# One of eight batches of a shared feed-forward moved behind the expert blocks, with the expert weights split over seven batches

## What was changed

Batches 0 to 6 stay in the shared stage; batch 7 (`LAST`) runs on TensorE from just before the last block's down matmuls, its input reloaded into a residual buffer. Its rows go to `res_dram` without the shared part, the blocks add to them, and they are loaded back (`r_last`) once all adds have landed; the other seven eighths are copied to the output while VectorE adds the shared part of the last batch, which is then stored to the output directly. The 64 pieces of expert weights are spread over 56 steps, and both low halves are made on VectorE; GpSimd issues its 64 scatters with nothing between. The loops over batches are unrolled.

```diff
+        def pieces_at(b, f):
+            s = b * NF + f
+            total, steps = E * 2 * PIECES, LAST * NF
+            return [(n // (2 * PIECES), n // PIECES % 2, n % PIECES)
+                    for n in range(total * s // steps, total * (s + 1) // steps)]
...
@@ SyncE
-            store_x2(B - 1)
+            sp.wait_ge(x2_ready, at(LAST, NT, NT))
+            sp.dma_start(rows(res_dram[0:N, :], LAST), res[:]).then_inc(x2_stored, 16)
...
+            store_batch(LAST - 2)
+            sp.wait_ge(res_stored[1], 16 * (LAST // 2))
+            sp.dma_start(xt_last.rearrange("p k t -> p (k t)"), xt_dram[LAST]).then_inc(xt_loaded[1], 16)
...
             sp.wait_ge(added, 16 * MT * BLOCKS)
-            sp.dma_start(out.rearrange("b t c -> (b t) c"), res_dram[0:N, :]).then_inc(out_stored, 16)
-            sp.wait_ge(out_stored, 16)
+            sp.dma_start(r_last[:], batch_rows(res_dram, LAST)).then_inc(r_last_loaded, 16)
+            sp.dma_start(out[0:LAST].rearrange("b t c -> (b t) c"), res_dram[0:LAST * T, :]).then_inc(out_stored, 16)
+            sp.wait_ge(res_ready, B)
+            sp.dma_start(out[LAST].rearrange("(i p) c -> p i c", p=P), r_last[:]).then_inc(out_stored, 16)
+            sp.wait_ge(out_stored, 32)
@@ VectorE
+            def split(e, w, c):
+                dve.wait_ge(w_hi_done, at(e, 2 * PIECES, (2 + w) * PIECES + c + 1))
                 q = slice(c * SPLIT, (c + 1) * SPLIT)
+                nc.vector.tensor_tensor(weights[:, w, 1, e, q], stage[:, w, q], weights[:, w, 0, e, q],
+                                        ALU.subtract).then_inc((w_lo_done, w_lo_down_done)[w], 1)
...
+            def low_and_split(b, f):
+                low(b, f)
+                for e, w, c in pieces_at(b, f):
+                    split(e, w, c)
...
-            low(0, 0)
+            low_and_split(0, 0)
             choose(0)
-            low(0, 1)
+            low_and_split(0, 1)
             set_aside()
             choose(1)
...
+            low(LAST, 0)
+            low(LAST, 1)
             block_out(BLOCKS - 1, 0, BLOCKS - 2)
+            for f in range(2, NF):
+                low(LAST, f)
+            residual_last()
@@ ScalarE
+            for b in range(LAST):
                 for f in range(NF):
+                    hidden_out(b, f)
+                    for e, w, c in pieces_at(b, f):
+                        high(e, w, c)
...
+            for f in range(NF):
+                hidden_out(LAST, f)
@@ GpSimd
-            for b in range(2, B):
-                for c in range(PIECES):
-                    split_up(b, c)
-                    scatter_to(FIRST + EACH * (b - 2) + (c + 1 if c < PIECES - 1 else EACH))
+            for t in range(B * NT):
+                for n in range(2):
+                    scatter(t, n)
@@ TensorE
+            for f in range(LAG):
+                hidden_shared(LAST, f)
             block_down(BLOCKS - 1, expert(BLOCKS - 1), 0)
+            for f in range(LAG, NF):
+                hidden_shared(LAST, f)
+                out_shared(LAST, f - LAG)
+            for f in range(NF - LAG, NF):
+                out_shared(LAST, f)
```

More of the change, by code:

```diff
@@ L182, in decoder_kernel @@
         r_in = carve_2([P, 2, NT, C], F32)
+        xt_last = r_in[:, 1].rearrange("p i c -> p (i c)").bitcast(F16).rearrange("p (k t) -> p k t", k=2 * KC)
         s_gelu = carve_2([P, 2, T], F32)
@@ L215, in decoder_kernel @@
         m_gelu = carve_3([P, 2, 2, MB], F32)
+        r_last = m_gelu.rearrange("p q z t -> p (q z t)").rearrange("p (i c) -> p i c", i=NT)
         m_hi = carve_3([P, NF, MB], F16)
@@ L240, in decoder_kernel @@
         res_ready = sem("res_ready")
+        r_last_loaded = sem("r_last_loaded")
         res_stored = [sem("res_stored_0"), sem("res_stored_1")]
@@ L361, in decoder_kernel @@
         OUT_BANKS = (2, 4)
+        LAST = B - 1
+        def pieces_at(b, f):
[3 more added lines that the diff above has]
+                    for n in range(total * s // steps, total * (s + 1) // steps)]
         block = ctx.enter_context(nc.Block())
@@ L474, in _, with batch_rows, load_r @@
             sp.dma_start(sbd[:], A["sbd"]).then_inc(bias_in, 16)
-            def load_r(b, u):
-                sp.dma_start(r_in[:, u], x2_dram.rearrange("(b i p) c -> b p i c", p=P, i=NT)[bass.ds(b, 1)].rearrange("o p i c -> (o p) i c")
-                             ).then_inc(r_loaded[u], 16)
+            def batch_rows(t, b):
+                return t[b * T:(b + 1) * T, :].rearrange("(i p) c -> p i c", p=P)
+            def load_r(b):
+                u = b % 2
+                if b >= 2:
+                    sp.wait_ge(res_stored[u], 16 * (b // 2))
+                sp.dma_start(r_in[:, u], batch_rows(x2_dram, b)).then_inc(r_loaded[u], 16)
             def load_up(e):
@@ L483, in load_up, with load_down @@
                 sp.wait_ge(w_lo_done, at(e, PIECES, 2 * PIECES))
-                sp.sem_inc(passed, 1)
-                sp.dma_start(stage[:, 0, :], A["wu"][bass.ds(e, 1)].rearrange("o p n -> (o p) n")).then_inc(stage_in[0], 16)
-            def load_down(e, first=False):
+                sp.dma_start(stage[:, 0, :], A["wu"][e]).then_inc(stage_in[0], 16)
+            def load_down(e):
                 sp.wait_ge(w_hi_done, at(e, 2 * PIECES, 2 * PIECES))
-                if not first:
+                if e >= 1:
@@ L491, in load_down @@
                     sp.wait_ge(w_lo_down_done, at(e, PIECES, 0))
[L492 to L499, removed]
@@ L501, in next_xt @@
-            def next_xt(b, u):
-                sp.wait_ge(sh_done, at(b, NF, NF))
[L504 to L517, removed]
+                sp.dma_start(stage[:, 1, :], A["wd"][e]).then_inc(stage_in[1], 16)
@@ L518, in _, with store_batch, next_xt @@
+            def store_batch(b):
+                sp.wait_ge(res_ready, b + 1)
+                sp.dma_start(batch_rows(res_dram, b), r_in[:, b % 2]).then_inc(res_stored[b % 2], 16)
+            def next_xt(b):
+                sp.wait_ge(sh_done, at(b, NF, NF))
+                load_xt(b + 2, b % 2)
+            load_r(0)
             load_up(0)
-            load_down(0, True)
+            load_down(0)
             load_xt(1, 1)
-            load_r(1, 1)
+            load_r(1)
             load_up(1)
@@ L523, in _ @@
             load_down(1)
[L524 to L532, removed]
+            next_xt(0)
+            for b in (1, 2):
+                store_batch(b - 1)
+                load_up(b + 1)
+                load_r(b + 1)
+                load_down(b + 1)
+                next_xt(b)
@@ L534, in _ @@
+            load_up(4)
+            store_batch(2)
+            load_r(4)
+            load_down(4)
+            next_xt(3)
+            load_up(5)
+            store_batch(3)
+            load_down(5)
+            load_r(5)
+            load_up(6)
+            next_xt(4)
+            load_down(6)
+            store_batch(4)
+            load_r(6)
+            load_up(7)
+            load_down(7)
             sp.wait_ge(tokens_put, 16 * 2 * B * NT)
             sp.dma_start(slot_rows[:], slot_dram.rearrange("(r c) o -> r (c o)", c=P)).then_inc(slots_loaded, 16)
-            store_batch(B - 2, 0)
@@ L537, in _ @@
-            store_batch(B - 1, 1)
-            for u in range(2):
-                sp.wait_ge(res_stored[u], 16 * (B // 2))
+            store_batch(LAST - 2)
+            sp.wait_ge(res_stored[1], 16 * (LAST // 2))
+            sp.dma_start(xt_last.rearrange("p k t -> p (k t)"), xt_dram[LAST]).then_inc(xt_loaded[1], 16)
+            store_batch(LAST - 1)
+            sp.wait_ge(res_stored[0], 16 * (B // 2))
+            sp.wait_ge(x2_stored, 16 * B)
             sp.wait_ge(w_lo_done, PIECES * (E + 2))
@@ L928, in low, with residual, residual_last @@
                 nc.vector.tensor_tensor(s_lo[:, f % RING, :], s_gelu[:, f % 2, :], s_hi[:, f % RING, :], ALU.subtract).then_inc(s_lo_ready, 1)
-            def split_down(b, c):
-                dve.wait_ge(w_hi_done, at(b, 2 * PIECES, 3 * PIECES + c + 1))
+            def split(e, w, c):
+                dve.wait_ge(w_hi_done, at(e, 2 * PIECES, (2 + w) * PIECES + c + 1))
                 q = slice(c * SPLIT, (c + 1) * SPLIT)
[L934 to L940, removed]
+                nc.vector.tensor_tensor(weights[:, w, 1, e, q], stage[:, w, q], weights[:, w, 0, e, q],
+                                        ALU.subtract).then_inc((w_lo_done, w_lo_down_done)[w], 1)
+            def residual(b):
+                u = b % 2
+                dve.wait_ge(r_loaded[u], 16 * (b // 2 + 1))
+                dve.wait_ge(s_out_done, b + 1)
                 r = r_in[:, u].rearrange("p i c -> p (i c)")
                 nc.vector.scalar_tensor_tensor(r, ps[:, OUT_BANKS[u]:OUT_BANKS[u] + 2, :].rearrange("p b c -> p (b c)"), 0.1, r,
+                                               ALU.mult, ALU.add).then_inc(res_ready, 1)
+            def residual_last():
+                dve.wait_ge(r_last_loaded, 16)
+                dve.wait_ge(s_out_done, B)
```

(117 more changed lines are left out.)

## The computation

```python
scores = jax.nn.sigmoid(x_flat @ gate_w.T + gate_bias)
top_scores, top_idx = jax.lax.top_k(scores, 2)              # 2 of 8 experts
top_scores = top_scores / (top_scores.sum(-1, keepdims=True) + 1e-06)
w = jnp.zeros((T, E)).at[jnp.arange(T)[:, None], top_idx].add(top_scores)
h1 = jnp.einsum('th,efh->etf', x_flat, Wu) + bu[:, None, :]
y = jnp.einsum('etf,ehf->eth', gelu(h1), Wd) + bd[:, None, :]
combined = jnp.einsum('te,eth->th', w, y)
shared = (gelu(x_flat @ sWu.T + sbu) @ sWd.T + sbd) * 0.1
x = x + combined + shared
```

## Baseline

| | us |
|---|---|
| time, median of 3 (lowest to highest) | 1475.21 (1474.15 to 1475.26) |
| time of the profiled execution | 1477.97 |
| its span | 1476.2 |
| TensorE matmul busy in the span | 1311.0 (89%) |
| VectorE / ScalarE / GpSimd busy | 946.7 / 702.5 / 688.1 |
| from issue to landing, a 1 MB load of down weights (median) | 8.1 |
| from issue to landing, a 512 KB store from the work region (median) | 3.5 |
| residual of one shared batch on VectorE (mean, L942) | 1.2 |

### Profiler output for the unedited kernel

One profiled execution on the slowest core, in us unless ns is written; L12 is line 12 of the kernel. 1 busy time (PEld: TensorE's weight loads), 2 busy tenths in 40 slices (PEclk: granted clock), 3 DMA queues, 4 the chain that ended last, 5 costly groups with the idle time before them and its releaser, 6 DMA issues.

```text
span 1476.2 us, 32470 instructions
## 1 busy us (share of the span) xinstructions
PE 1311.0 (89%) x9538; PEld 890.4 (60%) x9539; DVE 946.7 (64%) x2514; ACT 702.5 (48%) x1307; POOL 688.1 (47%) x1231
## 2 busy tenths in 40 slices
PE   5688979889799798897989699998999999999993
PEld 3235545445454454554535376667888888888882
DVE  4888868778686786886853464445555555655551
ACT  2464765645656556466563466663233223223320
POOL 4271552724616337146251347762555455555541
PEclk8699999999999899999999899999999999999997
DMA  4000130300302103002050448762223322322334
GB/s 153 30 1 29 35 110 2 115 29 1 125 18 93 50 1 115 29 21 94 1 172 14 176 140 161 197 149 72 43 50 46 46 47 45 50 43 50 46 46 129
DMA packets 61782, 102.31 MB, mean 69 GB/s; under 512 B 7712, under 2 KB 51182, under 8 KB 59198
## 3 DMA queue, kind: packets, MB, share of 16 engines
q1 hardware_dynamic: 44685, 80.99, 18.2%
q0 software_dynamic: 17024, 20.53, 9.1%
HBM read 74.30 MB, written 31.60 MB: 72 GB/s over the span
## 4 chain that ended last, share of the span: by engine, by line
PE 64%; DVE 13%; issue 8%; POOL 7%; ACT 4%; DMA 1%; DVEq 0%; SPq 0%; POOLq 0%; ACTq 0%
PE ps L1911 14%; PE ps L1897 14%; PE ps L1658 6%; PE ps L1823 5%; PE ps L1808 5%; PE ps L1572 4%; PE ps L1647 4%; PE ps L1618 3%; DVE ps L659 3%; POOL weights_region L1357 2%; POOL weights_region L1336 2%; PE ps L1600 2%; DVE work_region L659 1%; PE ps L1560 1%; PE ps L1885 1%
## 5 line engine op out<-in xcount | busy, mean ns | idle before, releaser
L1276 ACT ACTIVATE work_region<-ps,bup 128x256 f32<-128x256 f32 x312 | 131.1, 471 | 312.2 <-PE ps L1897 307.0
L659 DVE CUSTOM_DVE_ANT_0 ps<-ps,work_region 128x512 f32<-128x512 f32 (+3 forms) x512 | 234.5, 523 | 18.1 <-PE ps L1572 16.0
L1911 PE MATMUL ps<-weights_region,work_region 128*128 x1872 | 218.8, 273 | 5.3 <-issue 1.0
L1897 PE MATMUL ps<-work_region,weights_region 128*128 128x256 f16 x1872 | 213.6, 275 | 1.1 <-DVE work_region L1005 1.1
L1357 POOL TENSOR_SCALAR_AFFINE_SELECT weights_region<-weights_region 128x128 f32<-128x128 f32 x512 | 149.6, 322 | 117.5 <-ACT weights_region L1099 114.5
L1099 ACT ACTIVATE weights_region<-ps 128x512 f32<-128x512 f32 (+1 forms) x256 | 167.1, 703 | 75.0 <-PE ps L1600 73.9
L1911 PEld LDWEIGHTS ps<-weights_region,work_region 128*128 128x128 f16 x1872 | 177.0, 98 | 38.3 <-issue 17.3
L1897 PEld LDWEIGHTS ps<-work_region,weights_region 128*128 x1872 | 184.5, 99 | 23.9 <-issue 1.3
L1491 POOL DMA_INDIRECT res_dram<-work_region,g_dest x78 | 135.0, 1730 | 80.8 <-DVE work_region L1027 62.9
L1572 PE MATMUL ps<-weights_region 128*128 128x512 f16 (+3 forms) x512 | 112.4, 313 | 19.3 <-DVE work_region L659 17.6
L1647 PE MATMUL ps<-work_region,weights_region 128*128 128x512 f32 x256 | 119.4, 607 | 4.2 <-ACT work_region L1105 4.2
(11 more groups left out here) (174 smaller groups left out, 2096.6 us busy)
## 6 DMA issues: line engine op xcount, KB each, us to landing
work_region<-in_x SPq DMA_DIRECT2D x16, 512.0 KB, 4.0
weights_region<-in_ctx SPq DMA_DIRECT2D x8, 1024.0 KB, 6.9
weights_region<-in_ctxT SPq DMA_DIRECT2D x8, 1024.0 KB, 9.0
work_region<-in_wu SPq DMA_DIRECT2D x8, 1024.0 KB
work_region<-in_wd SPq DMA_DIRECT2D x8, 1024.0 KB, 8.1
work_region<-in_xT SPq DMA_DIRECT2D x8, 512.0 KB, 4.3
x_dram<-work_region SPq DMA_DIRECT2D x8, 512.0 KB, 3.5
xh_dram<-work_region SPq DMA_DIRECT2D x8, 512.0 KB, 3.2
```

The costliest lines, as they stand in the source:

```text
L659: ins = nc.vector.tensor_tensor_reduce(ps[:, 3 + r, c:c + w], ps[:, 3 + r, c:c + w], mask[:, T - w:T], 1.0, -BIG, ALU.add, ALU.max, mx[:, ...
L1897: ins = nc.tensor.matmul(ps[:, f // 2, (f % 2) * MB:(f % 2 + 1) * MB], weights[:, 0, w, bass.ds(e, 1), c:c + P].rearrange("p o n -> p (o n)"),
L1911: ins = nc.tensor.matmul(ps[:, 4 + u, i * C:(i + 1) * C], a[:, f, i * P:(i + 1) * P], weights[:, 1, w, bass.ds(e, 1), f * C:(f + 1) * C].r ...
```

## Expected

The prediction took TensorE to bound the shared stage at 21.28 us a batch; -21.3 (batch removed) + 4 (end) + 4 (first two batches) + 2 (reloads) = -11, so 1464 us, range 1457 to 1471.

## On the chip

New time over old: 0.9919, so faster.

| | us |
|---|---|
| kernel before, median of 10 (lowest to highest) | 1475.24 (1468.67 to 1480.16) |
| changed kernel, median of 10 (lowest to highest) | 1463.09 (1460.05 to 1466.71) |
| ratio, 95% interval | 0.9919 (0.9899 to 0.9938) |
| profiled execution of the changed kernel, and its span | 1462.21, 1460.2 |

The account below looks back on a forecast made before the run.

Parts of the forecast that it names:

- The main mechanism: Shared stage: TensorE sets the pace with matmuls back to back, so one batch taken out saves 21.3 us.
- the end: After the last block: the eighth batch's matmuls, residual and store, queued behind the copy, end the kernel 4 us later, at 1480.
- the third term: First two batches: weight splits on VectorE ahead of the choosing of experts cost about 2 us in each, +4 us.
- the fourth: Shared stage: single staging buffers have about 9.3 us to reload against 8.1 us to landing; 2 us added.
- One batch out of the TensorE-bound stage: Shared stage: bias matmuls of successive batches start 21.28 us apart; one batch fewer there gives 21.3 us less.
- the two hidden steps: Ahead of the last block's down matmuls: 2.6 us of the eighth batch, partly filling a wait, moving everything later by about 2.2 us.
- The first two batches: Each VectorE weight split ahead of the routing work adds 0.69 us, less what GpSimd's splits slowed: about 2 us per batch.
- The reloads: Eight experts in seven batches leave staging buffers about 9.3 us until next use, against 8.1 us to landing: +2 us.
- The slower side: Shared stage: fourteen reloads each 1.5 us late, TensorE waiting each time, 21 us more, about 1483 us; chance of slower 0.05.

## Looking back

### Why the prediction was right, and which of its terms were not

The cause of the gain is the eighth batch's move. The kernel became 12.15 us faster (1475.24 to 1463.09, ratio 0.9919, 0.9899 to 0.9938); with that batch put back into the shared stage, and with it the single copy at the end, and the rest of the change kept, it took 1478.68 us against 1478.24 of the kernel before, ratio 1.0006 (0.9981 to 1.0032). Outside the attention stage, which the change doesn't touch, two traces of the kernel before took 653.3 and 652.5 us, two of the changed kernel 644.8 and 637.7: 11.6 us less on the mean. Forecast was 1464, by -21.3 + 4 + 4 + 2 = -11: one batch less in the stage that TensorE limits, a longer end, weight splits ahead of the routing work in the first two batches, and late reloads of the weights' staging buffers. The main mechanism holds, and so does the end; the third term failed and the fourth was too small. That the total came so near is in part luck: the third was 5.6 us too high, the fourth 7.3 us too low in one trace of the changed kernel and 1.5 in the other.

**One batch out of the TensorE-bound stage, -21.3 us: right.** In the kernel before matmuls stood back to back at full clock, 21.28 us a batch; in the changed kernel the undisturbed intervals are 21.27 and 21.28, and there is one fewer.

**The end, +4 us: right (3.5 us in the first pair of traces, 2.7 to 4.1 over all pairs of the two kernels' traces).** TensorE was idle from its last down matmul to the end, over 20 us, so a batch fits there nearly for nothing. The terms came as forecast: the two hidden steps ahead of the down matmuls moved these by 1.8 us (2.2 forecast), the remaining matmuls took 18.7 us (18.7), the residual 1.23 (1.2). The forecast then let the copy of seven eighths end a little after that and put the last store behind it, and this is what sets the end. The store was issued at 1454.96, the copy's last packet ended at 1458.11, the last sixteenth of the store began at that moment, and the span ended 2.11 us later; in all five traces with the batch at the end that distance is 2.11 or 2.12 us. So the store took 5.2 us from its issue to the end of the span, not the 3.5 us that it would have added by itself in the forecast.

**The first two batches, +4 us: wrong, it was -1.6 us (30.3 to 28.7 for the first interval, nothing in the second).** The step that failed is the price of the splits that VectorE makes ahead of the routing work, 0.69 us each "less what GpSimd's splits slowed": that slowing was put too low, and the clock was left out. The routing work did wait for the first weights on VectorE, 2.85 us. But with GpSimd's subtractions of 1.2 us gone from beside it, the operations with two inputs in SBUF fell from 1.38 and 1.22 to 0.42 us, and TensorE resumed no later than before, 18.0 us after the attention's last store before the change and 18.1 after. In the second batch TensorE was never held, 21.28 us before and 21.27 after, so VectorE's added work there cost nothing. The 1.6 us lie behind the point where TensorE resumed, in the granted clock: 0.70 and 0.73 in the two stretches of 3 us that follow it in the kernel before, 1.00 at the same place in the changed one, where six matmuls that took 2.56 us took 1.29. In the kernel before TensorE had been idle for 2.70 us in one piece until then, in the changed one for 1.56 and 1.17 us with matmuls between. With the batch put back into the shared stage and the splits left on VectorE the first interval was 28.7 us too, so this gain goes with what stayed of the change and not with the batch. The Trainium skill (SBUF — State Buffer, the section on two separate sides) says that VectorE and GpSimd share a port pair by an exclusive lock, which a VectorE operation with two SBUF inputs needs against a GpSimd one that reads SBUF. The trace agrees: a reduction, with one input, took 0.42 us with a GpSimd subtraction beside it from its start to its end.

**The reloads, +2 us: the mechanism is right, the term was too small: 9.3 and 3.5 us in two traces of the changed kernel, and 3.5 with the batch put back.** The forecast set 9.3 us between a staging buffer's last split and its next use against a load of 8.1 us. That median was taken over the kernel before, where it cost nothing. In the stretch with the scatters a 1 MB load took 10.3 and 11.3 us in the first trace of the changed kernel. With the scatters left out, in one execution, it took 5.8 and 4.8, and nothing was lost, though SyncE issued loads, stores and row loads in the same order. Five traces with the scatters and the shorter time lost 0.9 to 9.3 us. So the lateness goes with the scatters. That it also needs the shorter time to reload is argued and not shown by itself: the kernel before has scatters beside its loads too (8.8 us for the down weights between 873 and 963 us), but one expert per batch, and it lost nothing. The largest single wait has a second part, SyncE's order. Expert 4's down weights went out 10.6 and 9.3 us after their buffer was free in the two traces of the changed kernel, behind a row load that waited for a store, and ScalarE waited 9.1 and 7.0 us for them. With weight loads issued ahead of stores and row loads they went out at once and that wait was gone; the same expert's up weights then came late, and 4.1 and 0.9 us were lost. The time (1459.71 against 1461.03 of the changed kernel in the same call) can't be told apart. The Trainium skill (DMA: Bandwidth & Descriptors, the section on queues, rings and completion order) has each DMA engine take turns between queues, packet by packet. By that, a scatter's small packets would take turns with the loads'; the trace agrees in so far as a MB on SyncE's queue cost 6.3% of the engines' window beside the scatters and 3.6% without.

**Attention: no term, and -7.5 us in the traced pair.** From one batch's row store to the next, four intervals take 95.3 to 95.6 us in the changed kernel's trace and the same four 95.4 to 98.3 in that of before, where the granted clock was 0.74 between 480 and 500 us (0.91 after the change). The kernel before, profiled twice, ended it at 822.9 and 817.5. This is why the pair of spans shows 16.0 us and the medians 12.15. Whether a small part of it goes with the changed kernel (815.4 and 816.5 in its two traces) isn't settled.

**The slower side,** all fourteen reloads 1.5 us late and TensorE waiting each time, came nearest in the first trace: six waits of ScalarE for weights, 24.2 us together, of which 9.3 us, the lower clock after the longest one included, reached TensorE.

### What to carry to other kernels

A stage bound by one engine gains by handing work to a stretch in which that engine only waits for others. Price the move by the chain that will end last there, here 3.5 us for a batch of 21.3. When work that paces single-buffered loads is compressed, compare the time left for a reload with the landing time in that very stretch, beside whatever else uses the DMA engines, and not with a median over the kernel. An engine that issues in order passes a slow store on to every load behind it, and a last store waits for the copy in front of it: ask what each transfer stands behind. When two traces are compared, take the stages apart first: an untouched stage that differs is a measure of the noise.

### What the runs showed of the hardware that was not expected

60 scatters of 8 bytes a row, 0.06 MB of the 12.5 MB that moved in 80 us, went with loads of 1 MB that took 10.3 and 11.3 us beside them, and 8.3 to 9.9 in four other traces, against 5.8 and 4.8 us without scatters. A store that was issued 3.2 us before the last packet of a 3.5 MB copy ended could finish only behind that packet, 1.4 us after it by the packet records. The same attention code took 5.4 us more or less from one execution of the same program to another, 0.7% of that stage, with the granted clock differing in some stretches.
